# The order of routing, statistics and slots on each engine of a macaron FFN kernel

## The edit

Orders are changed in every engine's stream, buffers and banks follow them, `KNOWN` goes from 4 to 5 (so that eight slots, not six, are in the early table), and the late table becomes four functions that are called at four places. No arithmetic on the rows is added or left out. The cuts inside the late table are left out below.

```diff
--- before.py
+++ after.py
@@ -34,7 +34,7 @@
 PAIRS = N // SLOT
 SINGLES = EXPERTS - 1
 NSLOT = PAIRS + SINGLES
-KNOWN = 4
+KNOWN = 5
 EARLY_SLOTS = KNOWN * GROUP // SLOT - (EXPERTS - 1)
 LATE_PAIRS = PAIRS - EARLY_SLOTS
 REGION = N // P + 1
@@ -464,7 +464,7 @@
 
 def turned_bank(b, g, c):
 
-    return b.bank(6 + c if g == NG - 1 else c)
+    return b.bank((7, 0)[c] if g == NG - 1 else c)
 
 
 def bids_bank(b, g):
@@ -479,6 +479,7 @@
         pe.wait_ge(f["z2"], g + 1)
         if g == NG - 1:
             pe.wait_ge(f["x2"], 2 * NG)
+            pe.wait_ge(f["slo"], 3)
         else:
             pe.wait_ge(f["zlo"], 2 * min(g + 3, NG))
             if g + 3 > NG:
@@ -614,11 +615,12 @@
         rv(k, 0, 2)
         if k >= 2:
             r.bidT(k - 2)
-        rv(k, 2, 4)
+        rv(k, 2, 3)
         if s and k == 0:
             setup_bids()
         if k + 1 < NG:
             transpose_z(pe, b, f, k + 1)
+        rv(k, 3, 4)
         if k >= 2:
             r.prefix(k - 2)
         if k:
@@ -641,13 +643,13 @@
 def ffn_b_tensor(pe, b, f, s):
     r, slot, last = routing_tensor(pe, b, f, s), slot_tensor(pe, b, f, s), NG - 1
     slot.K(0, 0)
+    slot.sT(1, 0)
+    slot.sT(1, 1)
     r.bidT(last - 1)
     slot.K(0, 1)
     r.prefix(last - 1)
     r.T2(last)
-    slot.sT(1, 0)
     slot.K(1, 0)
-    slot.sT(1, 1)
     slot.K(1, 1)
     r.bids(last)
     slot.sT(2, 0)
@@ -710,7 +712,7 @@
         if j == 0:
             pe.wait_ge(f["hlo"], 2 * (NG - 1))
         elif j == 1 and part == 1:
-            pe.wait_ge(f["hlo"], 2 * NG - 1)
+            pe.wait_ge(f["x2"], 2 * NG - 1)
         elif j == 2 and part == 1:
             pe.wait_ge(f["bd"], NG)
         elif j == 2:
@@ -768,7 +770,7 @@
     def V(j):
         pe.wait_ge(f["hrlo"], 4 * j + 4)
         if j == 0:
-            pe.wait_ge(f["slo"], 3)
+            pe.wait_ge(f["hlo"], 2 * NG)
             if s:
                 pe.wait_ge(s.v_lo, V_ITEMS)
         else:
@@ -917,21 +919,21 @@
         if k >= 2:
             r.conf(k - 2)
         sig_r(k, 1)
-        g_hi(k, 0)
+        if k + 1 < NG:
+            z_hi(k + 1)
         if k:
             r.z2(k - 1, range(2, GT))
+        g_hi(k, 0)
+        y(k)
         g_hi(k, 1)
-        if k + 1 < NG:
-            z_hi(k + 1)
         if k:
             if s and k == 1:
                 act.wait_ge(s.lo, EARLY)
             r.h_hi(k - 1)
-        y(k)
-        if k:
-            r.bd(k - 1)
         if k + 2 < NG:
             normalize(act, b, f, k + 2, range(GT))
+        if k and k < NG - 1:
+            r.bd(k - 1)
 
 
 def ffn_b_scalar(act, b, f):
@@ -991,20 +993,22 @@
 
     shi(0, 0)
     shi(0, 1)
+    r.bd(last - 1)
     relu(0, 0)
     square(0, 0)
     relu(0, 1)
     square(0, 1)
-    r.z2(last, range(GT))
+    shi(1, 0)
+    r.z2(last, range(0, 2))
+    shi(1, 1)
     r.conf(last - 1)
+    r.z2(last, range(2, GT))
     relu(0, 2)
     sigm(0)
     square(0, 2)
     relu(0, 3)
-    shi(1, 0)
     r.h_hi(last)
     gated(0)
-    shi(1, 1)
     relu(1, 0)
     square(1, 0)
     relu(1, 1)
@@ -1215,6 +1221,8 @@
         link(dve.tensor_scalar(tile, tile, 2.0, None, ALU.mult))
         for e in range(1, EXPERTS):
             link(dve.tensor_scalar(tile[:, e:e + 1], tile[:, e:e + 1], float(e * REGION), None, ALU.add))
+
+    def late_starts():
         for k in range(EXPERTS):
             dve.tensor_scalar(row(k), pos, one(k), None, ALU.is_ge)
         for e in range(EXPERTS):
@@ -1235,14 +1243,16 @@
             dve.tensor_tensor(row(2), row(2), row(3 + e), ALU.subtract)
             link(dve.scalar_tensor_tensor(row(7), row(3 + e), tile[:, e:e + 1], row(7), ALU.mult, ALU.add))
         link(dve.tensor_tensor(row(8), row(4), row(5), ALU.add))
-        dve.tensor_tensor(b.is1[:, at], row(0), row(8), ALU.add)
-        dve.tensor_tensor(b.is2[:, at], row(1), row(5), ALU.add)
-        link(dve.scalar_tensor_tensor(b.start[:, at], row(2), float(PAD_TILE), row(7), ALU.mult, ALU.add))
+        dve.tensor_tensor(b.is1[:, late], row(0), row(8), ALU.add)
+        dve.tensor_tensor(b.is2[:, late], row(1), row(5), ALU.add)
+        link(dve.scalar_tensor_tensor(b.start[:, late], row(2), float(PAD_TILE), row(7), ALU.mult, ALU.add))
+
+    def late_numbers():
         dve.memset(b.cs[:], 0.0)
-        numbers(at, rows_of_weights(f["flag"]))
+        numbers(late, rows_of_weights(f["flag"]))
 
     r.link, r.h_lo, r.residual, r.bid_sum, r.gates, r.win, r.rank = link, h_lo, residual, bid_sum, gates, win, rank
-    r.early_slots, r.late_slots = early_slots, late_slots
+    r.early_slots, r.late_tiles, r.late_places, r.late_starts, r.late_numbers = early_slots, late_tiles, late_places, late_starts, late_numbers
     return r
 
 
@@ -1306,24 +1316,27 @@
         dve.tensor_copy(b.bias[:, 0:2, :], b.bank(7)[:, 0:2 * CC].rearrange("p (m c) -> p m c", m=2)).then_inc(s.bias, 1)
         split_lo(dve, early, RV, EARLY, s.hi, s.lo, RV)
         dve.wait_ge(s.bias, 1)
+    r.stats2 = stats2
     for k in range(NG):
-        if k:
-            r.residual(k - 1)
+        if k + 2 < NG:
+            row_stats(dve, b, f, n, k + 2)
         gv(k, 0)
         if k >= 2:
             r.bid_sum(k - 2)
             r.gates(k - 2)
-        gv(k, 1)
+            r.win(k - 2)
+        if k + 1 < NG:
+            z_lo(k + 1)
         if s and k == 0:
             dve.wait_ge(s.bias_mm, 2)
             dve.wait_ge(s.memz, 3)
             dve.tensor_copy(b.bbias[0:BIDS, :], b.bank(5)[0:BIDS, 0:1]).then_inc(s.bias, 1)
+        if k >= 2:
+            r.rank(k - 2)
+        if k:
+            r.residual(k - 1)
+        gv(k, 1)
         g_lo(k)
-        if k >= 2:
-            r.win(k - 2)
-            r.rank(k - 2)
-        if k + 1 < NG:
-            z_lo(k + 1)
         if k:
             r.h_lo(k - 1)
         if s and k == 1:
@@ -1331,10 +1344,9 @@
             dve.tensor_copy(b.tri[:], b.trif[:])
             dve.tensor_copy(b.maskb[:], b.maskf[:])
             dve.tensor_copy(b.identb[:], b.ident[:])
-        if k + 2 < NG:
-            row_stats(dve, b, f, n, k + 2)
         x2(k)
-        stats2(k)
+        if k < NG - 1:
+            stats2(k)
         if s and k == 1:
             dve.wait_ge(s.kb_mm, 1)
             dve.tensor_copy(b.kbias[:, 0:2], b.bank(5)[:, 0:2 * HC].rearrange("p (e h) -> p e h", e=2))
@@ -1396,18 +1408,19 @@
 
     slo(0, 0)
     slo(0, 1)
+    r.stats2(last)
     sq(0, 0)
+    slo(1, 0)
     r.bid_sum(last - 1)
     sq(0, 1)
+    slo(1, 1)
     r.gates(last - 1)
+    sq(0, 2)
     r.win(last - 1)
-    sq(0, 2)
     r.rank(last - 1)
-    slo(1, 0)
     gated(0)
+    r.h_lo(last)
     r.residual(last)
-    r.h_lo(last)
-    slo(1, 1)
     sq(1, 0)
     sq(1, 1)
     sq(1, 2)
@@ -1420,21 +1433,28 @@
     orow(0)
     sq(2, 0)
     sq(2, 1)
-    sq(2, 2)
     r.rank(last)
     slo(3, 0)
     slo(3, 1)
+    sq(2, 2)
     gated(2)
     orow(1)
-    r.late_slots()
+    r.late_tiles()
     for j in range(3, NSLOT):
-        for n in range(3):
-            sq(j, n)
+        sq(j, 0)
+        sq(j, 1)
         if j + 1 < NSLOT:
             slo(j + 1, 0)
             slo(j + 1, 1)
+        sq(j, 2)
         gated(j)
         orow(j - 1)
+        if j == 3:
+            r.late_places()
+        elif j == 4:
+            r.late_starts()
+        elif j == 5:
+            r.late_numbers()
     orow(NSLOT - 1)
 
 
@@ -1507,9 +1527,26 @@
             pool.wait_ge(s.v_hi, i + 1)
             pool.tensor_tensor(lo, raw, hi.bitcast(F32), ALU.subtract).then_inc(s.v_lo, 1)
 
+    def k_in(j):
+        if j == EARLY_SLOTS:
+            pool.wait_ge(f["flag"], 1)
+        e = pool.value_load(b.slots[0:1, 3, j:j + 1], min_val=0, max_val=EXPERTS - 1)
+        if j >= 2:
+            pool.wait_ge(f["Ks"], 4 * (j - 1))
+        for p in range(2):
+            pool.dma_start(b.kx[j % 2][p][:].rearrange("p c n -> p (c n)"), b.firsts[bass.ds(e * P, P), p]
+                           ).then_inc(f["k_in"][j % 2], 16)
+
     rs1(0)
     rs1(1)
     for k in range(NG):
+        if k == NG - 1:
+            pool.wait_ge(f["early"], 1)
+            if s:
+                for one in s.stored:
+                    pool.wait_ge(one, 32)
+            k_in(0)
+            k_in(1)
         if k:
             rowz(k - 1)
         if k + 2 < NG:
@@ -1518,13 +1555,14 @@
             pool.drain()
         if k >= 2:
             scatter(k - 2)
-        rs2(k)
+        if k < NG - 1:
+            rs2(k)
         if s and k == 4:
             v_lo(0, 5)
         if s and k == 5:
             v_lo(5, V_ITEMS)
     tail = Named()
-    tail.rowz, tail.scatter, tail.pads = rowz, scatter, pads
+    tail.rs2, tail.rowz, tail.scatter, tail.pads, tail.k_in = rs2, rowz, scatter, pads, k_in
     return tail
 
 
@@ -1549,47 +1587,36 @@
                                     b.o[p][:, t, :], None, bounds_check=N - 1, oob_is_err=False
                                     ).then_inc(f["o_out"][p], 16)
 
-    def k_in(j):
-        if j == EARLY_SLOTS:
```

(48 more changed lines are left out.)

## The program it belongs to

```python
xln = _ln(x, ln1_w, ln1_b)
att_out = jax.nn.sigmoid(xln @ Wr) * (xln @ Wv) @ Wo
rwkv_state = xln @ Ws
x = x + att_out
h = _ln(x, ln2_w, ln2_b)
...
bids = confidences * capital_shares * difficulty + affinity
winners = jnp.argmax(bids, axis=-1)
...
scale = win_conf / (jax.lax.stop_gradient(win_conf) + 1e-06)
hr = jnp.square(jax.nn.relu(jnp.einsum('nc,ech->enh', flat_h, K_rwkv)))
out_rwkv = jnp.einsum('enh,ehc->enc', hr, V_rwkv)
out_trans = flat_h @ W1 * jax.nn.sigmoid(flat_state @ W2) @ W3
all_out = jnp.concatenate([out_rwkv, out_trans[None]], axis=0)
final = jnp.einsum('ne,enc->nc', onehot, all_out) * scale
return x + final.reshape(B, T, C)
...
x = L0_attn_x
x = x + 0.5 * _L0_ffn_ref(_layernorm(x, axis=-1), ...)
x = x + _L0_attn_ref(_layernorm(x, axis=-1), ...)
x = x + 0.5 * _L0_ffn_ref(_layernorm(x, axis=-1), ...)
```

## Where the time went without the edit

| | before |
|---|---|
| median of three executions | 1187.36 us (1182.25 to 1187.36) |
| the profiled execution, and its span | 1182.58 us, 1180.9 us |
| TensorE busy | 916.3 us (78%) |
| VectorE busy | 711.3 us (60%) |
| ScalarE busy | 589.3 us (50%) |
| GpSimd busy | 537.0 us (45%) |
| mean granted TensorE clock | 0.908 |

### Profiler output for the unedited kernel

One profiled execution on the slowest core, in us unless ns is written; L12 is line 12 of the kernel. 1 busy time (PEld: TensorE's weight loads), 2 busy tenths in 40 slices (PEclk: granted clock), 3 DMA queues, 4 the chain that ended last, 5 costly groups with the idle time before them and its releaser, 6 DMA issues.

```text
span 1180.9 us, 20296 instructions
## 1 busy us (share of the span) xinstructions
PE 916.3 (78%) x6490; PEld 850.7 (72%) x6490; DVE 711.3 (60%) x1870; ACT 589.3 (50%) x1279; POOL 537.0 (45%) x656
## 2 busy tenths in 40 slices
PE   7875544686999999788998898754466877998997
PEld 6764434576988899677987787654455877988886
DVE  5466586767555545365766667766566784555553
ACT  4644443552555554255554556644345535555553
POOL 2424355555555666380222001443355556666554
PEclk8877777898999999989999999987779897999999
DMA  6312312655455554120111123022134464555442
GB/s 225 125 54 100 118 46 112 197 175 170 144 144 151 156 155 139 64 86 9 51 59 46 36 81 108 18 72 89 54 133 139 140 197 142 153 168 153 145 126 64
DMA packets 72831, 134.18 MB, mean 114 GB/s; under 512 B 7407, under 2 KB 54383, under 8 KB 72561
## 3 DMA queue, kind: packets, MB, share of 16 engines
q0 software_dynamic: 19232, 73.75, 19.0%
q1 hardware_dynamic: 53488, 59.02, 16.5%
HBM read 89.42 MB, written 44.64 MB: 114 GB/s over the span
## 4 chain that ended last, share of the span: by engine, by line
DVE 17%; PE 14%; issue 10%; POOL 8%; ACT 5%; POOLq 2%; DMA 2%; DVEq 0%; ACTq 0%; SPq 0%
PE bank L419 6%; PE banks4to L1879 3%; PE banks4to L419 3%; POOL hr_lo L1541 2%; POOL out_x L1548 2%; DVE slot_zT_lo L1360 2%; DVE pT_lo L2169 1%; POOLq L1590 1%; ACT p L2039 1%; PE bank L1891 1%; DVE chunk_max L2159 1%; DMA routed_rows<-out_rows,row_index 1%; POOL attn_x L2267 1%; POOL routed_rows L1495 1%; DVE state_gate L1381 1%
## 5 line engine op out<-in xcount | busy, mean ns | idle before, releaser
L1369 DVE TENSOR_TENSOR relu_squared<-relu 128x512 f32<-128x512 f32 (+1 forms) x108 | 110.4, 1025 | 206.9 <-POOL hr_lo L1541 160.2
L1541 POOL TENSOR_TENSOR hr_lo<-relu_squared,hr_hi 128x512 fp32r<-128x512 f32 (+1 forms) x144 | 175.9, 1239 | 113.4 <-ACT hr_hi L990 83.5
L419 PE MATMUL bank<-v_hi,hr_hi 128*128 x544 | 157.2, 289 | 6.8 <-POOL hr_lo L1541 6.8
L419 PE MATMUL bank<-v_lo,hr_hi 128*128 x544 | 154.2, 283 | 0.0
L419 PE MATMUL bank<-v_hi,hr_lo 128*128 x544 | 154.1, 283 | 0.0
L990 ACT CAST hr_hi<-relu_squared 128x512 fp32r<-128x512 f32 (+1 forms) x36 | 21.5, 597 | 201.1 <-DVE relu_squared L1383 201.1
L1457 POOL TENSOR_SCALAR rsqrt_work<-mean_var 128x4 f32<-128x4 f32 x16 | 3.6, 223 | 254.6 <-DVE mean_var L1051 254.6
L419 PEld LDWEIGHTS bank<-v_hi,hr_hi 128*128 128x128 f32 x544 | 104.4, 192 | 7.5 <-issue 7.5
L419 PEld LDWEIGHTS bank<-v_hi,hr_lo 128*128 128x128 f32 x544 | 104.3, 192 | 0.0
L419 PEld LDWEIGHTS bank<-v_lo,hr_hi 128*128 128x128 f32 x544 | 104.1, 191 | 0.0
L419 PE MATMUL bank<-slot_zT_hi,kx_hi 128*128 128x256 f32 (+1 forms) x288 | 84.8, 294 | 16.9 <-DMA kx_lo<-first_product_halves 9.4
(11 more groups left out here) (339 smaller groups left out, 3167.1 us busy)
## 6 DMA issues: line engine op xcount, KB each, us to landing
kx_hi<-first_product_halves POOLq DMA_DIRECT2D x36, 512.0 KB, 5.3
kx_lo<-first_product_halves POOLq DMA_DIRECT2D x36, 512.0 KB, 6.7
slot_z<-routed_rows SPq DMA_DIRECT2D x60, 256.0 KB, 3.0
slot_row<-routed_rows SPq DMA_DIRECT2D x30, 258.0 KB, 2.8
attn_x<-x_after_ffn SPq DMA_DIRECT2D x16, 256.0 KB, 2.9
attn_out<-x_after_ffn SPq DMA_DIRECT2D x16, 256.0 KB, 2.8
x_after_attention<-attn_out SPq DMA_DIRECT2D x16, 256.0 KB, 2.1
x_rows<-x_after_attention SPq DMA_DIRECT2D x8, 512.0 KB, 4.1
```

The costliest lines, as they stand in the source:

```text
L419: mm = pe.matmul(outv, w(pw), m(pm), start=(n_first and k == 0), stop=(n_last and k == 2))
L1369: dve.tensor_tensor(b.sq[n % 2][:, :, 0:width(j)], one, one, ALU.mult).then_inc(f["sq"], 1)
L1541: pool.tensor_tensor(b.hr[j % 2][1][:, 2 * q:2 * q + 2, 0:m], b.sq[n % 2][:, :, 0:m], b.hr[j % 2][0][:, 2 * q:2 * q + 2, 0:m].bitcast(F32) ...
```

## On the chip

Run time went down by 4.6%.

| | before | after |
|---|---|---|
| median | 1184.8 us (1182.1 to 1187.36, 4 executions) | 1131.13 us (1128.35 to 1132.44, 4 executions) |
| ratio to before, 95% interval | | 0.9544 (0.951 to 0.958) |
| profiled execution, and its span | 1182.58 us, 1180.9 us | 1132.04 us, 1130.4 us |
| TensorE, VectorE, ScalarE, GpSimd busy | 916.3, 711.3, 589.3, 537.0 us | 935.5, 730.4, 585.9, 534.8 us |
| mean granted TensorE clock | 0.908 | 0.897 |

What follows compares the result with a forecast made beforehand. It took the scatter-residual loop to bound the groups and a GpSimd-VectorE chain the slots, with TensorE the next floor; 40 + 21 + 16 + 4 = 81 us, from 1187.4 to 1106 us, between 1078 and 1144 us.

Steps and rivals of the forecast that it cites:

- The first term: First half's groups, both FFNs: statistics first and residual behind the ranks return 40 us of 54.2 us waiting for the scatter.
- the price of the other side: First half's groups: the rest of the 54.2 us becomes waits for TensorE's output product and the earlier-read x rows.
- The second term: Slots: taking the next slot's low halves, 1.28 us, out of the GpSimd-VectorE loop gives 21 us.
- TensorE's 12.7 us as the floor: Slots: with the low halves out of the loop, TensorE's 12.7 us a slot limits the period, 13.86 us before.
- The count of 26 steady slots: Slots: some 26 steady slots gain 0.8 us each, 21 us.
- The third term: Late table on VectorE: in four parts behind three output rows it fits idle time, 8 us per FFN, 16 us.
- The fourth: Start of the slots: the new start gives perhaps 2 us in each FFN, 4 us.
- the early table would make the slots' loads late: Slower case: first half stalls as before, later early table delays slots' loads some 12 us per FFN, 1200 us; slower 0.03.

## Looking back

### Why the prediction's range held, and which of its terms did not

The prediction was 1106 us, between 1078 and 1144 us; 1131 us lies inside a range of 66 us, but only 54 of the forecast 81 us came. Nothing large cancelled: the two biggest terms were each some 15 us too high.

**The main cause is one move: VectorE computes the row statistics of group k + 2 at the head of its turn.** Before, they stood near the end of the turn; GpSimd needs them for its reciprocal roots, and those stand ahead of the scatter in its order. So the scatter went out at the end of the turn and landed in the next one, where VectorE waited for it with the residual (54.2 us in eight waits) and ScalarE with the second norm (45.1 us in eight). With this move alone the kernel before fell from 1186.8 to 1151.9 us, 35 us where the whole change brought 54 us, and both waits were gone though the residual still came ahead of the gates. With only this move taken out of the change the kernel rose from 1131.1 to 1160.4 us; VectorE, whose residual stayed late, did not wait, but ScalarE did again (42.1 us). The prediction named this loop and both moves that should break it; it did not see ScalarE's wait, and the residual's move was not needed.

**The first term, 40 us for the groups, came as 25.5 us.** Where VectorE had waited, most of the wait came back: in the second FFN, where it had waited 24.7 us, the four turns from group 2 to group 6 went from 104.1 to 81.9 us, 22.2 us less. The step that failed is the price of the other side, some 14 us of new waits for the output product and the x rows. VectorE's wait for the output product alone went from 4.2 us in 6 waits to 47.0 us in 27. The product itself became longer: its 24 matmuls a turn took 59.7 us over the sixteen turns before and 80.4 us after, at a lower granted clock (0.50 at 799 us after; 1.00, 0.55 and 0.61 at 743, 778 and 830 us before). With the statistics first and nothing else changed they took 66.6 us, VectorE waited 16.1 us for them, and the groups gained 16.2 and 16.6 us in the two profiles, more than the 10.4 and 15.1 us of the whole change. How much of the 47.0 us the clock made, and how much the new order, is not shown.

Two stretches that had never waited for the scatter became longer as well. The last turn of the second FFN, from the second norm's statistics of group 6 to the last output sum of group 7, took 15.9 us before and 21.2 us after; the early table's 4.2 us of VectorE (848.12 to 852.31 us) now stand in it, where before they stood in a turn that still waited 2.8 us for the scatter behind them. With the statistics first alone, the turn with the early table takes 23.4 us, those ahead of it 20.6 us. And the start, from the first statistics to the first second norm, went from 31.1 to 34.1 us. It is not the statistics that did this: with them put back it takes 34.1 us too. The first gate starts 22.0 us after the first statistics before and after. Behind it, the low halves of z now stand ahead of the second gate and wait 1.8 us for ScalarE, and the product takes 4.5 us, not 2.95 us. Kernels with the same first half began the first FFN's slots between 206.4 and 211.4 us. In the two that were 5 us early the product took 37.0 and 38.7 us in that FFN, in the whole change 40.0 us; the rest of that spread is not explained.

**The second term, 21 us for the slots, came as about 5 us.** The loop was read rightly: GpSimd's low half, VectorE's third square, the next slot's low halves, the gate, and back. Taking the low halves out (1.28 us) gave 0.4 us a slot, 13.86 to 13.45 us, and putting them back made the slots of the two profiles 5 us longer together; the kernel's median rose by 4 us, within the overlap of the two intervals. The step that failed is TensorE's 12.7 us as the floor. From 13.86 us that floor would have given 1.16 us a slot; the prediction counted 0.8 us without saying why, and that was still twice what came. The count of 26 steady slots was high too: the new order left seven in each FFN at the steady period. The instruction that moved into the freed place, the gate, now runs beside GpSimd's subtraction and takes 1.66 us, not 0.75 us: 0.91 of the 1.28 us came back. Making GpSimd's third low half wait for the gate brought it to 0.75 us again, the slot to 13.2 us, and the kernel to 1121.6 us; some 7 us of that lie in the slots, the rest in a part which that edit does not touch. The Trainium skill, "SBUF — State Buffer", section "Who interferes with whom", says that a VectorE instruction with two inputs in SBUF contends with a GpSimd instruction that reads SBUF, as the second input comes through a shared read interface. The traces agree: the gate reads two tiles and is held until GpSimd's 1.40 us from 1030.27 us are nearly over, while the low halves, which read a PSUM bank and one tile, took 1.29 us for two beside another GpSimd subtraction, no more than the 1.28 us of before.

**The third term, 16 us for the late table, came as 15 us, but not out of idle time.** With the table run in one piece again the changed kernel takes 1146.0 us, 15 us more. The parts stood on the critical path: the split took 12 us from slot 2 in each FFN, and a part of the table ahead of slot 4's squares made that slot 2 us longer. The fourth, 4 us for a sooner start of the slots, was small but right in kind: slot 0's output row comes 34 us after its first relu, not 37 us, in both FFNs, about 6 us together.

**What the prediction did not see is the pad rows.** The prediction feared that the early table would make the slots' loads late; what was late is the ninth slot's load. The change moves GpSimd's writes of the pad rows from ahead of slot 3 into the middle of slot 6, as there are two more early slots, and the queue that loads slot 8 waits for them (15.6 us), TensorE 6.6 us for the load. With the table in one piece, writing the pad rows early again was worth 8.6 us (1146.0 to 1137.4 us). Whether all of that can be had beside the split table was not tried: in the second FFN the table's last numbers were then ready at 965.96 us, and the writes went out at 972.28 us, so that they could go some 6 us sooner at most.

### What to carry to other kernels

A wait for a DMA is paid for where it is met, but made where the DMA is issued: follow the issuing engine's order back to what stands ahead of the issue, and move that. When such a wait goes, look at what it had hidden (here a table of 4.2 us and VectorE's wait for a product) and at the turns that never had it, and count them against the gain. An instruction taken out of a loop between VectorE and GpSimd changes which instructions run side by side, and one with two tile inputs may then cost more than was removed.

### What the runs showed of the hardware

- VectorE's `scalar_tensor_tensor` of 128x512 with two tile inputs took 0.75 us alone and 1.66 us beside a GpSimd `tensor_tensor` of the same size; a square of 0.69 us took 1.70 us in the same way, before and after.
- The granted TensorE clock in the second FFN's groups was 0.77 (0.79 before), though the turn became a fifth shorter. The output product after runs at the lower level: TensorE had waited 2.22 and 1.82 us on both sides of a transpose, the granted clock was 0.50, and the product's matmuls of 256 columns follow each other every 0.21 us, that is at 1.2 GHz. The bids' 512 columns right behind them take 0.23 us each, at a granted clock of 1.00 from 804.80 us, 2.4 GHz. TensorE's instructions in one turn after:

```profile
795.25 1.94 PE L489 MATMUL bank<-ident_sb,out_rows 128*128 128x128 f32 x8 [2.22 <-DVE zT_lo L1265]
799.00 0.58 PE L419 MATMUL banks4to<-w_hi,gT_hi 128*128 128x256 f32 x1 [1.82 <-DVE gT_lo L1277]
...
803.87 0.41 PE L419 MATMUL banks4to<-w_hi,gT_lo 128*128 128x256 f32 x1
804.08 0.41 PE L419 MATMUL banks4to<-w_lo,gT_hi 128*128 128x256 f32 x1
...
804.81 0.40 PE L498 MATMUL bank<-hT_hi,w_bid 128*128 128x512 f32 x1
805.04 0.39 PE L498 MATMUL bank<-hT_lo,w_bid 128*128 128x512 f32 x1
```

The product took 5.3 us of the 20.4 us turn in this way, and VectorE waited for its two halves. At the higher level the same 24 matmuls take 2.95 us, as the second FFN's first turn shows in the kernel before. These are that stretch, before, and the one above, after:

```profile
core 0: us, PE busy (x) PEld busy (x) DVE busy (x) ACT busy (x) POOL busy (x), PEclk, DMA share, GB/s
...
742.62:745.57 2.95, 2.95 (x24) 2.95 (x25) 2.92 (x11) 2.17 (x5) 0.00 (x0) 1.00 0.00 0
...
799.00:804.29 5.29, 5.29 (x24) 5.29 (x25) 1.84 (x3) 2.17 (x5) 2.08 (x3) 0.50 0.98 361
```

No run here held the product at the higher level through all turns, so what that would be worth to the kernel stays open.
